# Routing of two mixture layers: raw rows turned against a centred gate, ties broken by a scan, one search plane per choice

**Profiler page.** One profiled execution on the slowest core, in us unless ns is written; L12 is line 12 of the kernel. 1 busy time (PEld: TensorE's weight loads), 2 busy tenths in 40 slices (PEclk: granted clock), 3 DMA queues, 4 the chain that ended last, 5 costly groups with the idle time before them and its releaser, 6 DMA issues. The chain is left out here.

```text
span 657.3 us, 19464 instructions
## 1 busy us (share of the span) xinstructions
PE 568.1 (86%) x6564; PEld 503.6 (77%) x6565; DVE 470.3 (72%) x1192; ACT 389.0 (59%) x924; POOL 265.6 (40%) x305
## 2 busy tenths in 40 slices
PE   6877999999999658888889888988779999999970
PEld 6766889999998545767778674687768999999970
DVE  6744677887787657599678687568548688877854
ACT  2415878898874256721456423223468789888943
POOL 6034456666644345730000011120445566665440
PEclk9978999999999869999999899996899999999985
DMA  8972222001100040000000049322111010101106
GB/s 250 361 305 68 67 76 77 27 28 32 27 17 16 16 129 2 5 3 14 15 5 5 4 125 409 124 64 65 29 32 30 24 28 28 32 28 28 25 16 195
DMA packets 41240, 46.58 MB, mean 71 GB/s; under 512 B 7216, under 2 KB 33184, under 8 KB 40160
## 3 DMA queue, kind: packets, MB, share of 16 engines
q1 hardware_dynamic: 32224, 34.00, 15.4%
q0 software_dynamic: 4736, 9.71, 5.4%
q10 hardware_dynamic: 4224, 2.10, 1.1%
HBM read 35.69 MB, written 10.09 MB: 70 GB/s over the span
## 5 line engine op out<-in xcount | busy, mean ns | idle before, releaser
L867 PE MATMUL k_y_ps<-kan_w,k_basis 128*128 x1056 | 127.4, 280 | 8.3 <-DVE k_basis L964 5.4
L867 PEld LDWEIGHTS k_y_ps<-kan_w,k_basis 128*128 128x128 f32 x1056 | 123.9, 196 | 10.1 <-issue 9.9
L857 PE MATMUL k_z_ps<-kan_w,k_basis 128*128 x528 | 119.9, 380 | 1.8 <-issue 1.8
L1130 ACT ACTIVATE k_sig<-k_h1T 128x256 f32<-128x256 f32 x264 | 84.4, 402 | 53.1 <-DVE k_h1T L989 43.3
L857 PEld LDWEIGHTS k_z_ps<-kan_w,k_basis 128*128 128x128 f32 x528 | 97.7, 190 | 14.5 <-issue 2.3
L964 DVE SCALAR_TENSOR_TENSOR k_basis<-k_sig 128x512 f32<-128x512 f32 x132 | 85.8, 691 | 15.7 <-ACT k_sig L1130 13.4
L1797 ACT ACTIVATE got<-p_ps 128x960 f32<-128x960 f32 (+1 forms) x44 | 39.2, 944 | 43.2 <-PE p_ps L1652 43.1
L1123 ACT ACTIVATE k_sig<-k_h0T 128x128 f32<-128x128 f32 x280 | 59.2, 293 | 4.3 <-DVE k_h0T L952 4.3
L683 POOL DMA_INDIRECT y_rows<-k_y,k_rows x33 | 33.2, 1005 | 49.6 <-DVE k_y L996 31.7
L1723 DVE TENSOR_REDUCE p_minus_max<-p_ps 128x6 f32<-128x960 f32 (+1 forms) x44 | 45.8, 1116 | 4.9 <-PE p_ps L1617 4.4
L835 PE MATMUL m_z_ps<-m_xT,m_w 128*128 128x128 f32 x304 | 42.2, 283 | 6.5 <-issue 2.8
(11 more groups left out here) (270 smaller groups left out, 1091.2 us busy)
## 6 DMA issues: line engine op xcount, KB each, us to landing
kan_w<-in_L_ffn_kan_sl_W_dram SPq DMA_DIRECT2D x16, 1024.0 KB, 12.6
x_rows<-got SPq DMA_DIRECT2D x4, 1024.0 KB, 8.8
mlp_w<-in_L_ffn_mlp_W_dram SPq DMA_DIRECT2D x2, 1024.0 KB, 5.7
mlp_w<-in_L_ffn_mlp_W_dram SPq DMA_DIRECT2D x8, 256.0 KB, 6.5
got<-y_rows SPq DMA_DIRECT2D x8, 256.0 KB, 4.9
got<-y_rows ACTq DMA_DIRECT2D x8, 256.0 KB, 5.4
xs<-in_L_attn_x_dram SPq DMA_DIRECT2D x4, 256.0 KB, 3.7
s_cos<-in_cos_dram SPq DMA_DIRECT2D x8, 128.0 KB
```

The source lines that it names most:

```text
L857: last = nc.tensor.matmul(z_ps, basis0[:, g], k.kan_w0[:, bass.ds(e, 1), g], start=(g == 0), stop=(g == G - 1))
L867: last = nc.tensor.matmul(y_ps, basis1[:, g, c], k.kan_w1[:, bass.ds(e, 1), c, g], start=(g == 0 and c == 0), stop=(g == G - 1 and c == F2 ...
L1130: ins = nc.scalar.activation(sig1[:, g], h1T[:], ACT.Sigmoid, bias=float(-GRID[g]))
```

**Old kernel.**

| | before |
|---|---|
| median of 3 runs | 655.26 us (652.48 to 661.35) |
| the profiled execution: its own time / its span | 659.14 us / 657.3 us |
| first routing: first transposition to last gather issued | 7.72 to 43.41 us |
| second routing: first normalised tile to last gather issued | 434.28 to 466.68 us |
| busy, share of the span | PE 86%, DVE 72%, ACT 59%, POOL 40% |
| mean granted TensorE clock | 0.94 of full speed |
| 0 to 18.7 us | PE busy 13.20 us, DVE 10.19, DMA share 0.86, 262 GB/s |
| 18.7 to 46.0 us | PE busy 22.39 us, DVE 18.59, DMA share 1.00, 367 GB/s |
| 436 to 448 us | PE busy 11.26 us, DVE 7.45, granted clock 0.71 |
| 448 to 468 us | PE busy 16.94 us, DVE 13.87, granted clock 0.66 |

**Computes.**

```
x = x + 0.5 * ffn(layernorm(x), gate_W, ...)
x = x + attention_block(layernorm(x), ...)
x = x + 0.5 * ffn(layernorm(x), gate_W, ...)

ffn(x):
    logits = x @ gate_W                          # 128 x 8
    probs = softmax(logits)
    rw, sel = top_k(probs, 2); rw = rw / rw.sum(-1)
    w_full = sum(one_hot(sel, 8) * rw, over the two choices)
    mlp_out = gelu(x @ mlp_W1 + b1) @ mlp_W2 + b2          # 4 experts
    h0 = layernorm(x, g0, b0); basis0 = 1 - tanh((h0 - grid) / 2)^2
    z = basis0 @ kan_W0 + b; h1 = layernorm(z, g1, b1)
    kan_out = rswaf(h1) @ kan_W1 + b                       # 4 experts
    out = sum over experts of expert_out * w_full
```

**Patch.**

- The gate's columns are centred once (each minus its mean over the channels), and PE turns the raw x and multiplies it with that, without the scale of the layer norm, which is positive and does not change the order of a token's logits. The scale comes in again in the weights: the second weight is exp of the gap of the two best logits times the scale.
- Statistics stay on DVE; POOL makes both scales and both shifts (`scale2`, `shift2`); ACT writes both normalised copies from x, 32 activations instead of 16, and SyncE stores them chunk by chunk. The KAN weights are loaded behind these stores.
- Among equal logits the first is kept by one scan that starts anew at each token, in place of three operations with `first_wins`; the counts over the tiles are one scan in place of eight.
- Slots are found with one plane for each choice (`found_ps[0]`, `found_ps[1]`), which hold the token number, in place of one plane for tile and one for lane. The products of choice 0 can start before the planes of choice 1 are built.
- Constants are made in two parts; in the second routing the last chunk of `finish_attention` is added in `route` itself; the register load and the weights move behind the row table; ACT loads the Sigmoid table at the end of `route`.

```diff
+    def on_vector(self, dve, g, nth):
...
+        nc.vector.tensor_scalar(k.var2[:, part, 0], k.mv[:, part, 1], EPS, None, ALU.add)
+        nc.vector.tensor_scalar(k.var2[:, part, 1], k.mv[:, part, 1], 1.0 + EPS, EPS * EPS, ALU.mult, ALU.add)
+    def on_gpsimd(self, pool, g, nth):
+        nc.gpsimd.tensor_tensor(k.scale2[:, part], k.var2[:, part], bc(k.minus_half[:, part], 2, 2),
+                                ALU.pow).then_inc(self.powered, 1)
...
+        nc.gpsimd.tensor_tensor(k.shift2[:, part], k.scale2[:, part], bc(k.minus_mean[:, part], 2, 2),
+                                ALU.mult).then_inc(self.scaled, 1)
@@ route, DVE
-                    statistics(0)
-                    statistics(1)
-                    normalize(0)
...
+                    nc.vector.scalar_tensor_tensor(k.gate_centred[:], sum_ps, -1.0 / C, k.gate_w[:], ALU.mult,
+                                                   ALU.add).then_inc(gate_ready, 1)
...
+                    nc.vector.tensor_tensor(k.xs[:, part], k.xs[:, part], s.last_ps[:], ALU.add).then_inc(last_added, 1)
...
-                    link(nc.vector.tensor_tensor(ties[:, j], ties[:, j], bc(k.first_wins[:], 1, NT), ALU.mult))
-                    link(nc.vector.tensor_reduce(first[:, j], ties[:, j], AX.X, ALU.max))
-                    link(nc.vector.tensor_tensor(pick[:, j], ties[:, j], bc(first[:, j], 2, NE), ALU.is_equal))
-                link(nc.vector.tensor_tensor(chosen[:], pick[:, 0], pick[:, 1], ALU.add))
-                for e in range(NE):
-                    last = nc.vector.tensor_tensor_scan(up_to[:, :, e], k.scan_ones[:], chosen[:, :, e],
-                                                        0.0, ALU.mult, ALU.add)
+                    link(nc.vector.tensor_tensor_scan(seen[:, j].rearrange("p t e -> p (t e)"),
+                                                      k.same_token[:].rearrange("p t e -> p (t e)"),
+                                                      ties[:, j].rearrange("p t e -> p (t e)"), 0.0, ALU.mult, ALU.add))
+                    link(nc.vector.scalar_tensor_tensor(pick[:, j], seen[:, j], 1.0, ties[:, j], ALU.is_equal, ALU.mult))
...
-                dve.wait_ge(counts_ready, 1)
+                dve.wait_ge(sums_ready, 1)
...
+                    nc.vector.tensor_tensor(in_slot[:, j], bc(slot_f[:, j], 1, NS), k.lane_of[:, 0:NS],
+                                            ALU.is_equal).then_inc(in_slot_ready, 1)
+                    dve.wait_ge(in_slot_ready, j + 1)
+                    nc.vector.tensor_tensor(numbers[:, j], in_slot[:, j], bc(k.token_no[:, j], 1, NS), ALU.mult)
+                    nc.vector.tensor_tensor(in_row[:, j], bc(row_f[:, j], 1, P), k.lane_of[:],
+                                            ALU.is_equal).then_inc(in_row_ready, 1)
...
-                link(nc.vector.tensor_copy(found[:], found_ps[:]))
...
+                link(nc.vector.tensor_scalar(by_first[:], found_ps[0], -1.0, None, ALU.add))
+                dve.wait_ge(found_ready, 2)
+                link(nc.vector.tensor_tensor(token[:], by_first[:], found_ps[1], ALU.add))
+                nc.vector.scalar_tensor_tensor(k.rows_of[:, 0:NS, 0], token[:], 0.0, kan_rows[:], ALU.max,
+                                               ALU.add).then_inc(rows_ready, 1)
@@ route, SyncE
-                sp.wait_ge(xn_ready, NT)
-                sp.dma_start(rows[0], xn).then_inc(k.rows_in_dram[n], 16)
+                for g in range(NCH):
+                    part = slice(g * PART, (g + 1) * PART)
+                    sp.wait_ge(normed, g + 1)
+                    for x in range(2):
+                        sp.dma_start(rows[x, :, part], k.got[:, x, part]).then_inc(k.rows_in_dram[n], 16)
                 if n == 0:
...
+                    for e in range(E2):
+                        load_kan(sp, k, a, n, e)
@@ route, PE
-                        pe.wait_ge(xn_ready, t + 1)
-                        last = nc.tensor.transpose(xT_ps[g % 2][:, (t % 4) * P:(t % 4 + 1) * P], xn[:, t],
+                        last = nc.tensor.transpose(xT_ps[g % 2][:, (t % 4) * P:(t % 4 + 1) * P], k.xs[:, t],
                                                    k.ident[:])
...
+                    nc.tensor.matmul(sum_ps, k.ones[:], k.gate_w[:], start=True, stop=True).then_inc(gate_summed, 1)
...
-                        last = nc.tensor.matmul(logit_ps[:, t], xnT[:, t * P:(t + 1) * P], k.gate_w[:],
+                        last = nc.tensor.matmul(logit_ps[:, t], xT[:, t * P:(t + 1) * P], k.gate_centred[:],
...
+                    for t in range(NT):
+                        last = nc.tensor.matmul(found_ps[j], in_row[:, j, :, t], numbers[:, j, :, t], start=(t == 0),
+                                                stop=(t == NT - 1))
+                    last.then_inc(found_ready, 1)
@@ route, ACT
-                for t in range(NT):
-                    nc.scalar.activation(xh[:, t], xn[:, t], ACT.Copy, scale=rstd2[:, t:t + 1]).then_inc(xh_ready, 1)
...
+                    for t in range(g * PART, (g + 1) * PART):
+                        for x, dst in enumerate((xn, xh)):
+                            last = nc.scalar.activation(dst[:, t], k.xs[:, t], ACT.Identity, bias=k.shift2[:, t, x:x + 1],
+                                                        scale=k.scale2[:, t, x:x + 1])
+                    last.then_inc(normed, 1)
...
+                act.preload_act_table(ACT.Sigmoid)
```

More of the change, by code:

```diff
@@ L115, in keep_running, with begin_running @@
         nc.tensor.matmul(unused, k.ident[:], k.ident[:], start=True, stop=True)
+def begin_running(nc, k, unused, n):
+    for _ in range(n):
+        nc.tensor.matmul(unused, k.ones[:], k.ones[:], start=True, stop=True)
 def moe_tensors(nc, k):
@@ L121, in moe_tensors @@
     k.gate_w = sb("gate_w", [P, NE])
+    k.gate_centred = sb("gate_centred", [P, NE])
+    k.var2 = sb("var2", [P, NT, 2])
+    k.minus_mean = sb("minus_mean", [P, NT])
+    k.scale2 = sb("scale2", [P, NT, 2])
+    k.shift2 = sb("shift2", [P, NT, 2])
     k.kan_b0 = sb("kan_b0", [P, E2, F2])
@@ L223, in route @@
         sem = lambda name: k.moe_sem(name)
+        NCH = NT // PART
         xn, xh = k.got[:, 0], k.got[:, 1]
[L225 to L228, removed]
+        xT = sb("xT", [P, NT * P])
         top = sb("top", [P, TOPK, NT])
-        below = sb("below", [P, NT, NE])
-        prob = sb("prob", [P, NT, NE])
         rest = sb("rest", [P, NT, NE])
         ties = sb("ties", [P, TOPK, NT, NE])
-        first = sb("first", [P, TOPK, NT])
-        chosen = sb("chosen", [P, NT, NE])
+        seen = sb("seen", [P, TOPK, NT, NE])
         pick = sb("pick", [P, TOPK, NT, NE])
-        weighed = sb("weighed", [P, NT, NE])
+        gap = sb("gap", [P, NT])
+        second = sb("second", [P, NT])
         den = sb("den", [P, NT])
[L239 to L242, removed]
+        chosen = sb("chosen", [P, NE, NT])
+        up_to = sb("up_to", [P, NE, NT])
+        rows_i = sb("rows_i", [P, NE], I32)
+        rows_f = sb("rows_f", [P, NE])
+        rows_up_to = sb("rows_up_to", [P, NE])
         base = sb("base", [P, NE])
+        mlp_rows = sb("mlp_rows", [P, 1])
         n_mlp = sb("n_mlp", [P, 1])
         n_kan = sb("n_kan", [P, 1])
-        room = sb("room", [P, 1])
-        both = sb("both", [P, 1])
+        spread = sb("spread", [P, 1])
         half_f = sb("half_f", [P, 1])
@@ L257, in route @@
         slot_f = sb("slot_f", [P, TOPK, NT], F16)
[L258 to L262, removed]
+        in_row = sb("in_row", [P, TOPK, P, NT], F16)
+        in_slot = sb("in_slot", [P, TOPK, NS, NT], F16)
+        numbers = sb("numbers", [P, TOPK, NS, NT], F16)
+        by_first = sb("by_first", [P, NS])
         token = sb("token", [P, NS])
+        late = sb("late", [P, NS])
         kan_rows = sb("kan_rows", [P, NS])
@@ L267, in route @@
         tab = sb("tab", [P, 2, NS])
+        passed = sb("passed", [P, 2, E2 - 1, NS])
         xT_ps = [ps(f"xT_ps{i}", [P, 4 * P]) for i in range(2)]
         logit_ps = ps("logit_ps", [P, NT, NE])
[L270 to L273, removed]
+        cum_ps = ps("cum_ps", [P, NE, NT])
+        sum_ps = ps("sum_ps", [P, 4 * P])[:, 0:NE]
+        found_ps = [ps(f"found_ps{j}", [P, 4 * P])[:, 0:NS] for j in range(TOPK)]
+        b1_ps = ps("b1_ps", [P, E2 * FC]) if n == 0 else None
         b1_turned = sem("b1_turned")
         b1_rows_sb = sb("b1_rows", [E2 * FC, P])
-        var_ready, rstd_ready, xn_ready = sem("var_ready"), sem("rstd_ready"), sem("xn_ready")
+        gate_summed, gate_ready, last_added = sem("gate_summed"), sem("gate_ready"), sem("last_added")
         xT_ready, xT_copied = sem("xT_ready"), sem("xT_copied")
[L279 to L282, removed]
+        logits_ready, gap_ready, second_ready = sem("logits_ready"), sem("gap_ready"), sem("second_ready")
+        chosen_ready, up_to_ready = sem("chosen_ready"), sem("up_to_ready")
+        sums_ready, counts_ready = sem("sums_ready"), sem("counts_ready")
```

(98 more changed lines are left out.)

236 lines of the change are left out of this document (110 added, 126 removed).

**After the run.** Run time went down by 2.7%.

The kernel after takes 640.01 us (median of 4, 636.1 to 641.58) against 657.0 us for the kernel before (median of 4, one run more than in the table above): a ratio of 0.9734, 95% interval 0.9684 to 0.9784, so 2.7% faster. The profiled execution has a span of 638.5 us (before 657.3).

The account below looks back on a forecast made before the run. The prediction took both routings as serial chains that nothing covers. It summed about 8 us less in the first and about 9 in the second, took 2 back, giving 655 - 15 = 640 us, range 632 to 650.

Parts of the forecast that it names:

- PE starts 3 us earlier: First routing: without statistics ahead, PE starts at about 4.7 instead of 7.72, 3 us less; its work to the logits stays.
- PE's own 6.5 us remain, 4 us less: Second routing, last sum to logits (11.4 us): normalisation leaves the path, PE's work of about 6.5 us remains, 4 us less.
- Search 1.4 and sums 0.9 us: Each routing: four search steps dropped and eight scans made one, 1.4 us; DVE reads the sums before other products, 0.9.
- Searching products 1.8 us, by overlap: Each routing's slot search: half of the 32 products run while the second plane is built, 1.8 us less.
- Steps behind the products 0.8 us: Each routing, behind the searching products: the steps shrink from seven to three, 0.8 us less.
- ACT's 32 activations at 0.3 us: Writing the normalised copies: ACT's activations end some 10 us behind the logits, still ahead of the gathers.
- 2 us taken back for DVE's tail and the clock: Subtracted from the gain: 2 us for a longer tail on DVE before the blocks may start and for late clock.
- The way to end slower: KAN weights behind eight stores, and stores awaiting ACT, delay gathers and first KAN blocks: some 20 us, 660 us; slower chance 0.06.
- a microsecond of the chain is a microsecond of the end: Both routings: nothing else covers these serial chains, so each microsecond taken off shortens the end equally, once in each routing.

**Why the prediction was right, and where its steps were off.**

**Main cause.** Each routing is a serial chain that nothing covers, and the change made it 10.8 us (first) and 11.2 us (second) shorter. The largest part is that PE turns the raw rows as they arrive: logits 6.4 and 5.4 us earlier. With PE made to wait for the scales again and the rest of the change kept, the kernel took 658.39 us, as long as before (ratio 1.0006); PE then worked at its slower pace as well, so that run charges more than the wait. The rest is the shorter choice and search: from the logits to the first gather 5.0 us less in the first routing (21.9 to 16.9) and 6.5 less in the second (22.1 to 15.6). Between 1 and 6 us were given back in the first mixture, and the median fell by 17.0 us.

**The forecast of 640 us was met (640.01)**, but by terms that were too small on both sides: a gain of 17 less 2 taken back was forecast; the routings gained 22.1 and the first mixture gave back 6.0 in the profile. That the errors cancelled to within 0.1 us is luck. One sum was also off by itself: 11.4 us to the logits with 6.5 us of PE's work left is 4.9 us less, not 4.

- *PE starts 3 us earlier, since its 11.0 us to the logits are nearly all its own work.* The earlier start held: 4.17 us in place of 7.72. That the work would stay as long failed: it took 8.1 us, so the logits came 6.4 us earlier. Before, PE was indeed busy for all but 0.3 us from 7.7 to 18.6 us, but at the slower of two paces: its loads of 128x128 weights for the logits took 0.22 us each (16 in 3.54 us). After, the first 16 took 0.12 (eight in 0.97 us) and the last 16 took 0.22, at a granted clock of 0.50. So about 3.5 of the 6.4 us are the earlier start and 2.8 the pace. The pace is not fixed by the kernel: in a run with the same first routing, which only asserts the block counts, all 32 loads took 0.12 us and the work 6.5 us. A busy PE was taken for a PE at its pace.
- *Second routing: PE's own 6.5 us remain, 4 us less.* Right, a little small: 6.0 us remain, 5.4 less.
- *Search 1.4 and sums 0.9 us.* Right together: 2.0 us in the first routing and 2.5 in the second, for a forecast of 2.3. In the first the search up to the end of the counting scan gave only 0.9 us (4.95 to 4.05): three steps fell away and not four, and each of the two new scans takes 0.42 us where a step takes 0.29. The sums gave 1.1.
- *Searching products 1.8 us, by overlap.* Right in mechanism, too small: 3.0 us. Not only do the products of choice 0 run while the planes of choice 1 are built (22.98 us, before the second planes were done); each product also takes 0.108 us (16 in 1.73) in place of 0.182 (32 in 5.83), with 48 columns in place of 96.
- *Steps behind the products 0.8 us.* Right: 0.72.
- *ACT's 32 activations at 0.3 us end some 10 us behind the logits, ahead of the gathers.* The order held, the size did not: they take 0.388 us each (12.42 / 32; before 0.299) and end 12.7 us behind the logits, at 25.01 us, ahead of the row table (27.35). But a gather waits for the stores of these rows, and here the first one waited for the last store until 29.22 us; that stretch grew by 0.9 us. In two other executions with the same first routing, where the logits came 2 us earlier, no store held the first gather, which was issued at 27.0 and 27.4 us. Each has a bias per partition beside the scale now. The Trainium skill, "ScalarE: Activation LUTs", section "What ACT_TABLE_LOAD costs", puts each such pointer operand at about 93 ns; the trace agrees, with 89 ns. By that figure the 32 would have been estimated at 12.5 us.
- *2 us taken back for DVE's tail and the clock.* The size was too small and the place another: the tail cost 0.6 us in each routing (gather to first turned rows), the first mixture 1 to 6 us. The KAN weights, queued behind the stores, kept the DMA engines full until about 51 us (before 45), and gathers took 5.5 us in the median where they take 2.5 with free engines. That alone does not cost 6 us: in an execution with gathers as slow but a granted clock of 1.00 from 38 to 58 us, the first mixture was 1.0 us longer than before. Where the clock was 0.50 to 0.76 from 38 to 46 us and 0.50 to 0.63 from 52 to 58, it was 2.5 and 6.0 us longer. So the clock, which the forecast named, seems to have a large share; no run separates the two.
- *The way to end slower: KAN weights and stores hold the gathers up.* The mechanism was there at a fraction of the price, since the routing still ends earlier than before. A delay of 6.14 us put into the first routing ended the first mixture only 0.1 to 2.1 us later; the same delay in the second moved the end by 6.3 us in the profiled executions (the medians by 2.4). So the forecast's rule that a microsecond of the chain is a microsecond of the end held in the second routing and not in the first, which was shortened by more than arrived: beside it some 15 MB must pass (before: 18.7 us at 262 GB/s and 27.3 us at 367). Queueing the KAN weights earlier (all of them, or those of two experts) shortened the stretch from the first turned rows to the first KAN product to 17 to 18 us, but moved the first gather to 36 us, from 27.4 with the weights behind the stores, and gained nothing in time.

What stays open: the 2.8 us by which the second mixture was shorter in the profile. Three runs that leave this stage as it is, but for the assertion, took 186.2, 187.9 and 188.5 us for it, so it may be no more than the spread of executions. And how much of the 17 us the early logits alone are worth, since the run without them also waited longer than the kernel before and ran PE at its slower pace. And why PE kept the slower pace in the whole first routing before: it worked from 5.20 us on there, after the change from 0.98 on, and no run moves that start alone.

**What to carry to other kernels.**

Where a serial stretch leads from a load to a gather, ask of each operation whether the next engine needs its result or only its order: a positive scale per row does not change which logit is largest, so the statistics could leave the path. An engine can be busy and slow at once; compare the mean of the same operation in another stretch before its busy time is taken as work. And before a start is moved earlier, look at what else is due by then: here 11 us saved ahead of a load of 8 MB arrived only in part, while in the second routing, with the DMA engines free, 6.5 us of chain moved the end by 6.3.

**What the runs showed of the hardware.**

- PE, after 4.84 us without work, did the transpositions and logits of a whole routing at a granted clock of 0.50 (1.2 GHz), 10.3 us; with work up to the start it was granted 1.00 to 0.95 and took 6.0. The Trainium skill, "TensorE: Matmul & The Clock Gate", names these two states, 1.2 GHz when idle and 2.4 when busy; the windows above agree on the two levels. That work brings the higher one they do not show: PE was busy for all but 0.01 us of the three windows from 437.7 to 447.8 us and stayed at 0.50, and in the first routing of the kernel after the clock fell from 1.00 to 0.50 at about 8 us, after PE had been busy for 2.05 of 2.10 us.
- The column of the granted clock is no proof of pace: before, it says 1.00 from 15.0 to 18.6 us, while weight loads took 0.22 us each, as they do at 0.50 elsewhere (16 in 3.53 us from 8.64 us on in the kernel after).
- Asserting the four counts that are loaded into registers puts eight more instructions on PE ahead of a mixture: in the second routing the first gathered rows were turned 6.6 us after their gather in place of 4.5 (one execution each). With this alone the kernel took 644.20 against 640.01 us, ratios to before of 0.9794 and 0.9734, whose intervals overlap.
